# Copying each one-hot table to PSUM before its rounded half is subtracted, in a recommendation model's forward pass

## The edit

Each one-hot table is also copied, unrounded, from SBUF into two banks of PSUM that are not in use at this stage (tables 0, 2, 4, 6, 8 by ScalarE, tables 1, 3, 5, 7 by TensorE as a product with the identity). The subtraction reads this copy instead of the table in SBUF. There is one copy buffer, so each copy waits for the subtraction before it. Apart from that, the copy of x for step 0 is made later (at pack 9 instead of pack 1), and at the end TensorE and ScalarE do the transposes of the last tile's pairs between the two halves of the second layer of the tile before, and that tile's third layer after the last tile's first layer.

```diff
--- before.py
+++ after.py
@@ -54,7 +54,7 @@
     CH = [tables[f].shape[0] // RP for f in ONEHOT]
     CH_AT = [sum(CH[:n]) for n in range(NH)]
     CH_MAX = max(CH)
-    assert all(tables[f].shape[0] == RP * c and c % 2 == 0 for f, c in zip(ONEHOT, CH))
+    assert all(tables[f].shape[0] == RP * c and c * DIM == 2 * 512 for f, c in zip(ONEHOT, CH))
 
     PER = 2
     PACKS = PER * NH
@@ -94,7 +94,7 @@
     def turn_at(tile):
         d = tile // TD
         if d == STEPS - 1:
-            return last_layer2_at(0, M2) if tile % TD else STEP_USES * d
+            return last_layer1_at(M1) + 1 if tile % TD else STEP_USES * d
         return STEP_USES * d + 1 if tile % TD else max(STEP_USES * d - M2 - 1, 0)
 
     def layer1_at(d, m):
@@ -110,10 +110,10 @@
         return STEP_USES * (STEPS - 1) + 1 + m
 
     def last_layer2_at(t, m):
-        return last_layer1_at(M1) + t * (M2 + 2) + m
+        return last_layer1_at(M1) + (t * (M2 + 2) + m if t else 2 * m)
 
     def last_layer3_at(t):
-        return last_layer2_at(t, M2) + (t == 0)
+        return last_layer2_at(1, M2) if t else last_layer2_at(1, 0) - 1
 
     def group(j):
         return GATHERED[FG * j:FG * (j + 1)]
@@ -176,7 +176,9 @@
         b2_sb = w_all[:, small + M2 + M1:small + 2 * M2 + M1]
 
         vec_bank = [bank(f"vec_bank{n}") for n in range(2)]
-        work_bank = [bank(f"work_bank{n}") for n in range(2)]
+        work = ctx.enter_context(nc.psum_tensor("work", [P, 2, 512], fp32))
+        work_bank = [work[:, n, :] for n in range(2)]
+        whole = work[0:RP, :, :].rearrange("p n m -> p (n m)")
         sum_bank = [bank(f"sum_bank{n}") for n in range(2)]
         id_bank = [bank(f"id_bank{n}") for n in range(2)]
         last_bank = sum_bank + id_bank
@@ -191,6 +193,7 @@
         rows_numbered, row_f_set = sem("rows_numbered"), sem("row_f_set")
         ids_cast = sem("ids_cast")
         high_set, low_set = sem("high_set"), sem("low_set")
+        act_copied, pe_copied = sem("act_copied"), sem("pe_copied")
         w1x_summed = sem("w1x_summed")
         vec_filled, vec_drained = sem("vec_filled"), sem("vec_drained")
         work_filled, work_drained = sem("work_filled"), sem("work_drained")
@@ -269,13 +272,14 @@
                 nc.vector.tensor_copy(row_f[c][:], row_i[c][:]).then_inc(row_f_set, 1)
 
             def set_low(n):
-                size = CH[n] * DIM
-                whole = raw[n % RAWS][:, 0:size]
                 high = parts[:, 0, CH_AT[n]:CH_AT[n] + CH[n], :].rearrange("p c d -> p (c d)").bitcast(fp32)
                 low = parts[:, 1, CH_AT[n]:CH_AT[n] + CH[n], :].rearrange("p c d -> p (c d)")
-                dve.wait_ge(raw_loaded[n % RAWS], 32 * (n // RAWS + 1))
+                if n % 2 == 0:
+                    dve.wait_ge(act_copied, n // 2 + 1)
+                else:
+                    dve.wait_ge(pe_copied, n // 2 + 1)
                 dve.wait_ge(high_set, n + 1)
-                nc.vector.tensor_tensor(low, whole, high, ALU.subtract).then_inc(low_set, 1)
+                nc.vector.tensor_tensor(low, whole[:, 0:CH[n] * DIM], high, ALU.subtract).then_inc(low_set, 1)
 
             def set_pack(d, p):
                 n = p // PER
@@ -338,6 +342,12 @@
                 nc.scalar.copy(parts[:, 0, CH_AT[n]:CH_AT[n] + CH[n], :].rearrange("p c d -> p (c d)"),
                                raw[n % RAWS][:, 0:CH[n] * DIM]).then_inc(high_set, 1)
 
+            def copy_whole(n):
+                if n:
+                    act.wait_ge(low_set, n)
+                act.wait_ge(raw_loaded[n % RAWS], 32 * (n // RAWS + 1))
+                nc.scalar.copy(whole[:, 0:CH[n] * DIM], raw[n % RAWS][:, 0:CH[n] * DIM]).then_inc(act_copied, 1)
+
             def copy_x(d):
                 act.wait_ge(x_loaded[d % 2], 16 * (d // 2 + 1))
                 if d >= 2:
@@ -398,14 +408,18 @@
                                work_bank[use % 2][0:1, 0:nt * P].rearrange("o (t p) -> o t p", t=nt)
                                ).then_inc(work_drained, 1)
 
-            for n in range(CASTS):
+            set_high(0)
+            copy_whole(0)
+            for n in range(1, CASTS):
                 set_high(n)
             for p in range(PACKS):
                 if p % PER == 0 and p // PER + CASTS < NH:
                     set_high(p // PER + CASTS)
+                if p % PER == 0 and (p // PER) % 2 == 1:
+                    copy_whole(p // PER + 1)
                 if p % PER == PER - 1:
                     drain_sum(0, p // PER)
-                if p == 1:
+                if p == PACKS // 2:
                     copy_x(0)
                 if p in ROWS_AT_FIRST:
                     drain_rows(0, ROWS_AT_FIRST[p])
@@ -471,13 +485,13 @@
             drain_gram(TILES - 1, 1)
             drain_last1(3)
             drain_last2(0, 0)
+            drain_pairs(TILES - 1)
             drain_last2(0, 1)
-            drain_pairs(TILES - 1)
-            drain_last_y(0)
             for m in range(M1):
                 act.wait_ge(last_filled, m + 1)
                 nc.scalar.activation(h1[:, m, P:DS], last_bank[m][:, 0:P], ACT.Relu, bias=b1_sb[:, m:m + 1]
                                      ).then_inc(last_drained, 1)
+            drain_last_y(0)
             drain_last2(1, 0)
             drain_last2(1, 1)
             drain_last_y(1)
@@ -492,6 +506,14 @@
                 row = pick[:, pair:pair + 1]
                 nc.tensor.matmul(id_bank[pair % 2][:], bass.AP(row.tensor, row.offset, [row.ap[0], [0, P]]),
                                  idsT[:], start=True, stop=True).then_inc(id_filled, 1)
+
+            def copy_whole(n):
+                pe.wait_ge(low_set, n)
+                pe.wait_ge(raw_loaded[n % RAWS], 32 * (n // RAWS + 1))
+                for h in range(2):
+                    last = nc.tensor.matmul(work_bank[h][0:RP, :], ident[0:RP, 0:RP],
+                                            raw[n % RAWS][:, h * 512:(h + 1) * 512], start=True, stop=True)
+                last.then_inc(pe_copied, 1)
 
             def lookup(d, p):
                 n = p // PER
@@ -602,8 +624,11 @@
             spread_ids(0)
             spread_ids(1)
             pe.wait_ge(ident_set, 1)
+            copy_whole(1)
             for p in range(PACKS):
                 table_step(0, p)
+                if p % PER == PER - 1 and p // PER + 2 < NH and (p // PER) % 2 == 1:
+                    copy_whole(p // PER + 2)
                 if p in ROWS_AT_FIRST:
                     transpose_rows(0, ROWS_AT_FIRST[p])
 
@@ -680,15 +705,15 @@
                 nc.tensor.matmul(last_bank[m][:, 0:P], w1x[:, m * P:(m + 1) * P], xT[:, d % 2, P:DS],
                                  start=True, stop=False)
             last2(0, 0, work_drained, last_layer1_at(0))
+            transpose_pairs(TILES - 1)
             last2(0, 1, work_drained, last_layer1_at(0))
-            transpose_pairs(TILES - 1)
-            last3(0)
             pe.wait_ge(work_drained, turn_at(TILES - 1) + 1)
             for m in range(M1):
                 for b in range(KT):
                     last = nc.tensor.matmul(last_bank[m][:, 0:P], w1p[:, b, m * P:(m + 1) * P],
                                             pairsT[0:KP, b, P:DS], start=False, stop=(b == KT - 1))
                 last.then_inc(last_filled, 1)
+            last3(0)
             last2(1, 0, last_drained, 0)
             last2(1, 1, last_drained, 0)
             last3(1)
```

## The program it belongs to

```python
e = jnp.stack([tbl_0[ids[:, 0]], ..., tbl_25[ids[:, 25]]], axis=1)      # (2048, 26, 128)
sd = jnp.einsum('bfd,bd->bf', e, x)
ss = jnp.einsum('bfd,bgd->bfg', e, e)
iu, ju = jnp.triu_indices(26, k=1)
z = jnp.concatenate([x, sd, ss[:, iu, ju]], axis=1)
h = jnp.concatenate([z, x], axis=1)
h = jnp.maximum(h @ W_top1 + b_top1, 0.0)                               # 512
h = jnp.maximum(h @ W_top2 + b_top2, 0.0)                               # 256
y = h @ W_top3                                                          # 1
```

## The kernel as it stood

| | |
|---|---|
| measured time | 373.88 us |
| profiled execution | 373.85 us, its span in the trace 372.0 us |
| TensorE matmuls busy | 336.4 us, 90% |
| VectorE busy | 222.8 us, 60% |
| ScalarE busy | 187.5 us, 50% |
| GpSimd busy | 265.0 us, 71% |
| granted TensorE clock, mean | 0.995 of full speed |
| chain that ended last | TensorE 56%, GpSimd 28%, issue 10%, DMA 5% |
| lookup matmuls (L509), idle before them | 11.8 us, most of it until VectorE's subtraction |
| spreading of ids, a 512-column matmul (L493) | 0.49 us each |
| VectorE's fourth subtraction, wait before it | 0.54 us, for ScalarE's rounding |

### Its profile

One profiled execution on the slowest core, in us unless ns is written; L12 is line 12 of the kernel. 1 busy time (PEld: TensorE's weight loads), 2 busy tenths in 40 slices (PEclk: granted clock), 3 DMA queues, 4 the chain that ended last, 5 costly groups with the idle time before them and its releaser, 6 DMA issues.

```text
span 372.0 us, 13401 instructions
## 1 busy us (share of the span) xinstructions
PE 336.4 (90%) x6072; PEld 302.5 (81%) x6072; DVE 222.8 (60%) x317; ACT 187.5 (50%) x281; POOL 265.0 (71%) x279
## 2 busy tenths in 40 slices
PE   1777797899999999989998999999998999989986
PEld 0767697789989898879978898889978899877775
DVE  3999887935929294764919284683919375613020
ACT  2395164534638265544636356563736346463723
POOL 5878777777777777777777777777777777777500
PEclk9999999989999999999999999999999999999999
DMA  7995222212221221222221222212222222212100
GB/s 204 247 241 203 79 55 55 56 51 59 65 60 51 58 67 54 55 53 59 65 60 52 59 65 56 56 53 58 65 60 52 57 64 58 56 51 60 42 4 2
DMA packets 12368, 26.67 MB, mean 72 GB/s; under 512 B 5300, under 2 KB 6452, under 8 KB 12185
## 3 DMA queue, kind: packets, MB, share of 16 engines
q0 software_dynamic: 8704, 17.84, 18.4%
q1 hardware_dynamic: 3609, 7.98, 7.9%
HBM read 25.80 MB, written 0.01 MB: 69 GB/s over the span
## 4 chain that ended last, share of the span: by engine, by line
PE 56%; POOL 28%; issue 10%; DMA 5%; POOLq 0%; ACT 0%
POOL rows L260 28%; PE sum_bank L509 20%; PE vec_bank L539 9%; PE work_bank L564 9%; PE vec_bank L524 5%; DMA rows<-in_tbl,ids_all 4%; PE work_bank L573 4%; PE work_bank L560 4%; PE id_bank L493 1%; PE work_bank L645 1%; PE work_bank L580 1%; DMA ids_all<-in_ids 1%; PE work_bank L553 1%; PE sum_bank L689 0%; PE id_bank L689 0%
## 5 line engine op out<-in xcount | busy, mean ns | idle before, releaser
L260 POOL DMA_INDIRECT rows<-in_tbl,ids_all x272 | 264.2, 971 | 84.8 <-issue 80.1
L292 DVE TENSOR_TENSOR onehot<-id_bank,row_f 125x1024 fp32r<-125x1024 f32 x144 | 167.9, 1217 | 102.8 <-PE id_bank L493 53.5
L509 PE MATMUL sum_bank<-onehot,parts 125*128 125x256 f32 x1152 | 168.6, 292 | 11.8 <-DVE parts L278 7.1
L509 PEld LDWEIGHTS sum_bank<-onehot,parts 125*128 125x128 f32 x1152 | 150.9, 192 | 19.1 <-issue 16.4
L361 ACT COPY vecT<-vec_bank 128x512 f32<-128x512 f32 (+1 forms) x80 | 87.6, 1095 | 25.4 <-PE vec_bank L524 24.6
L352 ACT COPY vecT<-sum_bank 128x256 f32<-128x256 f32 x72 | 50.3, 698 | 35.8 <-PE sum_bank L509 35.8
L539 PEld LDWEIGHTS vec_bank<-vecT 128*26 128x26 f32 x4096 | 43.7, 103 | 19.9 <-issue 14.0
L539 PE MATMUL vec_bank<-vecT 128*26 128x26 f32 x4096 | 53.0, 192 | 7.0 <-issue 1.8
L524 PE MATMUL vec_bank<-ident,rows 128*128 128x128 f32 x272 | 43.4, 274 | 7.8 <-DMA rows<-in_tbl,ids_all 7.8
L385 ACT ACTIVATE late<-work_bank,w_all 128x256 f32<-128x256 f32 (+1 forms) x50 | 22.9, 458 | 47.7 <-PE work_bank L564 30.6
L302 DVE STREAM_TRANSPOSE late<-late 128x832 f32<-128x832 f32 x16 | 29.7, 1856 | 28.2 <-ACT late L370 28.2
(11 more groups left out here) (35 smaller groups left out, 82.0 us busy)
## 6 DMA issues: line engine op xcount, KB each, us to landing
rows<-in_tbl,ids_all POOLq DMA_INDIRECT x272, 2.5
late<-in_tbl SPq DMA_DIRECT2D x9, 480.0 KB
w_all<-in_weights SPq DMA_DIRECT2D x1, 1540.0 KB, 11.0
xT<-in_dense_t SPq DMA_DIRECT2D x8, 128.0 KB, 2.7
vecT<-in_ids_t SPq DMA_DIRECT2D x1, 256.0 KB, 2.8
late<-in_weights SPq DMA_DIRECT2D x1, 256.0 KB, 2.8
ids_all<-in_ids SPq DMA_DIRECT2D x1, 208.0 KB, 2.6
late<-in_tbl SPq DMA_DIRECT2D x9, 20.0 KB
```

Source lines behind the costliest of these rows:

```text
L260: nc.gpsimd.indirect_dma_start(rows[:, tile % TD, FG * j + n, :], None, tables[f], bass.IndirectOffsetOnAxis(ids_all[:, tile, f:f + 1], 0) ...
L292: nc.vector.tensor_tensor(onehot[:, use % RING, 0:width, :], bass.AP(got.tensor, got.offset, [got.ap[0], [0, width], [1, DS]]), bass.AP(nu ...
L509: last = nc.tensor.matmul(sum_bank[into % 2][:, 0:DS], parts[:, part, CH_AT[n] + c0 + c, :], onehot[:, use % RING, c, :], start=(p % PER = ...
```

## Timing with the edit

Change in run time: +1.1%.

The changed kernel takes 377.52 us (median of 10 runs, 376.88 to 379.92) against 373.59 us for the kernel before, run beside it (10 runs, 372.6 to 374.95). The ratio is 1.0109, with a 95% interval of 1.0088 to 1.013: about 4 us slower, where 367.0 us was forecast.

The account below looks back on a forecast made before the run. TensorE and GpSimd were taken to run neck and neck after the first table stage. Freed gathers (7.2 us), newly uncovered waits (0.7) and the tail (0.4) gave 373.9 - 7.2 + 0.7 - 0.4 = 367.0 us, range 365.2 to 369.6.

Parts of the forecast that it names:

- The subtraction from SBUF holds up the gathers, and one operand in PSUM frees them.: First table stage: gathers beside VectorE's SBUF subtraction take 1.85 instead of 0.94 us; nearly all of 7.2 us comes back.
- TensorE follows the gathers as far as its 7.8 us of waits for rows go.: Batch stages: with gathers ending 7.2 us earlier, TensorE gains 7.8 us of waiting less 0.6 us later start, 7.2 us.
- The first dot products start 0.6 us late, and the four TensorE copies fill gaps.: Start: one more ScalarE copy delays, moving x's copy returns 0.5 us; TensorE copies fit while it waits for VectorE.
- The 1.1 us for the first ScalarE copy: First table stage: the first subtraction waits for one more ScalarE copy of about 1.1 us.
- The strongest way to the other side: engines wait for each other for some 9 us, giving about 375 us.: Nine tables: single PSUM copy buffer costs about 1 us each, 7.8 us absorbed; about 375 us; slower given 0.02.
- Nothing else changes in the tail but 0.4 us gained by the new order.: Tail: last first-layer group no longer stands behind the previous tile's third layer, which took 0.60 us; 0.4 us gained.

## Review

### Why the prediction was wrong

The forecast was 367.0 us; the kernel takes 377.5. The main cause of the slowdown is in the last tile and is no part of the new work itself: the 32 added matmuls and weight loads on TensorE, with their waits, move the places where its instruction stream is cut into blocks of 256, so that it stops there for 1.17 and 2.17 us instead of 0.78 and 0.81 us, and then runs at half clock from 359 to 366 us. Adding 36 idle-time instructions to the kernel before, and nothing else, made it 377.27 us; adding 220 short ones to the changed kernel, so that the blocks end within one matmul of where they did, made it 373.86 us, level with the 373.8 us of the kernel before. The main cause of the missing gain is the late start that the copies bring. Of the 10.5 us between forecast and measurement some 7 are thus the late start and 3.7 the last tile.

Point by point:

- *The subtraction from SBUF holds up the gathers, and one operand in PSUM frees them.* Right: 264.2 us of gathers became 257.0, no gather takes 1.85 us any more, and the subtraction still takes 1.22 us. One detail was misread: the long gather doesn't end with the subtraction. It ran from 13.14 to 14.99 us and the subtraction from 12.96 to 14.18 us, so it looks held until shortly before the subtraction's end and then takes its usual 0.94 us. The Trainium skill, "SBUF — State Buffer", section "Who interferes with whom", says that a subtraction of this kind with two SBUF inputs contends only with GpSimd instructions that read SBUF, and infers that it leaves the writing of DMA descriptors alone. The gathers here read their ids from SBUF, so the trace agrees with the first sentence; it differs from the inference, if that is taken to cover such gathers, as those beside the subtraction took 1.85 us instead of 0.94, and the measurement decides. Whether the reading of the ids or the writing of descriptors was held, no run separates.
- *TensorE follows the gathers as far as its 7.8 us of waits for rows go.* Right. These waits are gone. From the first dot products to those of the last tile it took 311.7 us before and 302.6 us after, 9.1 us less. The 1.3 us over the waits fit with a stretch from 76 to 79 us in which the kernel before had a granted clock of 0.50, and which is at 1.00 now. With one table copied and no waits for copies, the kernel took 366.73 us: that part of the forecast holds to 0.3 us. There TensorE still waits 3.2 us for rows, since it can't overtake the gathers, and its last such wait ends at 344.06 instead of 350.73 us.
- *The first dot products start 0.6 us late, and the four TensorE copies fill gaps.* This step failed. They start 8.5 us late (50.07 against 41.59 us). The copies were taken as costing nothing, but an fp32 matmul is recorded as two, and a copy takes 1.98 us at best, 3.26 us where the granted clock had fallen to one half and 3.75 us for the first one, 11 us in all. They are no gap fillers either, because each stands in a loop through three in-order queues: subtraction, TensorE's copy, lookups or transposes, ScalarE's drains and rounding, ScalarE's copy, next subtraction. VectorE waited 10.3 us in it, where it had waited 2.2 us. The fourth copy and the eight lookups behind it ran at half clock after TensorE had stood idle for 2.81 us; by their rows at full clock (1.98 and 1.20 us instead of 3.26 and 2.30) this is an estimated 2.4 of the 8.5 us. The 1.1 us for the first ScalarE copy was about right, 1.01 us, but doesn't show, as the first table came 0.85 us earlier in this trace. With TensorE's copies cut short the dot products started at 46.9 us, with ScalarE's as well at 43.3 us. The price of the late start is the difference between 373.86 us (full copies, blocks as before) and 366.73 us (one table copied): 7.1 us, all of the gain, though some 0.5 us of it are shorter stops in the tail (1.11 instead of 1.56 us).
- *The strongest way to the other side: engines wait for each other for some 9 us, giving about 375 us.* The mechanism and its size were right (8.5 us), and it was given far too small a chance. Its time was too high, since the vanished waits absorbed the delay whole: the kernel would have been level.
- *Nothing else changes in the tail but 0.4 us gained by the new order.* This step failed too. The tail took 23.4 us instead of 18.8. The two "issue" gaps were in the trace of the kernel before, 1.6 us together, but the forecast put nothing for them; with the blocks shifted they grew to 3.3 us, and the half clock behind them is what is left to explain the rest, 2.9 us. The gain of the new order doesn't show: with the blocks back in place the tail took 18.9 us.

The sum: 366.7 us for free gathers, plus 7.1 us for the late start, plus 3.7 us for the last tile, gives 377.5 us. The terms are differences between the times of these kernels, so they add up by the way they are taken.

### What to carry to other kernels

When GpSimd issues many gathers, look whether they lengthen beside VectorE's operations on two SBUF operands; the cure is worth its time only if its copies stay off the loop that paces the other engines, so write that loop down, queue by queue, and price each copy from a row of its own type. Count the instructions that a change puts on an engine with thousands of short ones: look for idle time put down to "issue" in the middle of equal instructions, above all in the tail. A difference of 1% that no engine's work explains can be tested by adding idle-time instructions to the kernel before.

### What the runs showed of the hardware

- A place in TensorE's stream has a price of its own. Thirty-six instructions, added while TensorE waited for its input, cost 3.4 us (377.27 against 373.89 us of the runs beside them), and 220 added ones gained 3.7 us.
- The clock fell where the stops for instructions were long: the stops of 1.17 and 2.17 us, with 1.25 us of 26-column matmuls between them, were followed by 7 us at a granted clock of 0.52; with stops of 1.14 and 0.42 us there it stayed at 1.00. In each of the four traces with long stops it fell, but one run of such a kernel kept a mean of 1.00 and was some 2 us faster.
- Small matmuls aren't cheap in themselves: 110 with 128 columns of weights and 36 of data took 23.65 us at a granted clock of 1.00, 0.22 us each. One-column fp32 matmuls, recorded as 110 for 55, took 2.89 us.
